# Rsqrt on GpSimd, rounding and output bias on ScalarE in a ViT layer with state-space tokenizer

### What does this kernel compute?

```python
# tokenizer, L = 512
dt = exp(log_dt); dtA = A * dt[:, None]
Ct = B[None] * C / (1.0 - dtA / 2) * dt[:, None]
dA_log = log((1.0 + dtA / 2) / (1.0 - dtA / 2))
V = exp(dA_log[:, :, None] * l)                 # l = 0..511
h = 2.0 * einsum('chn,hnl->chl', Ct, V).real

# end of the attention, D = 512, 32 heads of 16; gk, gv: 16 landmark keys and values
ga = masked_softmax(einsum('bhqd,bhkd->bhqk', q, gk) * scale, g_mask)   # e / max(sum(e), 1e-9)
out_global = einsum('bhqk,bhkd->bhqd', ga, gv)
out = (1.0 - gate) * out_local + gate * out_global
h1 = h + out @ w_out + b_out

# start of the ffn
xn = (h1 - mean) / sqrt(var + 1e-5)
xq = quantize(xn)       # blocks of 32 share an exponent, few mantissa bits
```

### What does the change do?

In the tokenizer the phase activation adds the offset of 0.25 turns (off_r) itself, as an Identity with scale and bias; a second activation over the whole chunk adds the rounding constant ROUND from a tile `big`; VectorE keeps the subtraction alone, and the sine has no bias tile.

In attention_global VectorE makes variance + eps and a first guess of the rsqrt in one instruction each, and GpSimd does the three Newton steps and the product with the mean. The clamp of the softmax sum takes its floor from a tile. The output bias is loaded as 128 equal rows, and ScalarE copies it into the PSUM bank ahead of the projection, which then only accumulates; two matmuls ahead of the loop write the two banks once. The two banks of the projection swap places, the transposes become matmuls with is_transpose that start only their first part, the block exponents of tile j-1 are made one loop step later, and on GpSimd the gated sum comes before the scaling. The weights are loaded behind the first tile's inputs.

```diff
@@ -242,9 +244,16 @@
                 if ch >= 2:
                     act.wait_ge(nf_ready, ch - 1)
                 for t in range(CH):
-                    ins = act.activation(ph[:, ch % 2, t], c("iota_a"), ACT.Copy,
-                                         scale=par[:, 1, ch * CH + t:ch * CH + t + 1])
+                    ins = act.activation(ph[:, ch % 2, t], c("iota_a"), ACT.Identity,
+                                         scale=par[:, 1, ch * CH + t:ch * CH + t + 1], bias=c("off_r"))
                 ins.then_inc(ph_ready, 1)
+
+            def rounded(ch):
+
+                act.wait_ge(ph_ready, ch + 1)
+                if ch >= 2:
+                    act.wait_ge(r_ready, ch - 1)
+                act.activation(nf[:, ch % 2], ph[:, ch % 2], ACT.Identity, bias=big[:]).then_inc(rr_ready, 1)

             def tokens(ch):

@@ -259,12 +268,14 @@
             act.wait_ge(s_xd, 4)
             act.wait_ge(s_par, 2)
             phases(0)
+            rounded(0)
             for ch in range(NCH):
                 act.wait_ge(nf_ready, ch + 1)
-                act.activation(nf[:, ch % 2], nf[:, ch % 2], ACT.Sin, scale=-TWO_PI, bias=tau[:, 0:1]
+                act.activation(nf[:, ch % 2], nf[:, ch % 2], ACT.Sin, scale=-TWO_PI
                                ).then_inc(sin_ready, 1)
                 if ch + 1 < NCH:
                     phases(ch + 1)
+                    rounded(ch + 1)
                 if ch:
                     tokens(ch - 1)
             tokens(NCH - 1)
@@ -278,6 +289,7 @@
                     n = st.mark(f(a))
                 return n

+            st.mark(dve.memset(big[:], ROUND))
             dve.wait_ge(s_act, 2)
             dt = nat[:, 0, 0, 0:2]
             hdt, ear, zr, zi = nat[:, 2, 0, 0:2], nat[:, 1], nat[:, 3], nat[:, 4]
@@ -378,10 +390,7 @@

             def fractions(ch):

-                dve.wait_ge(ph_ready, ch + 1)
-                if ch >= 2:
-                    dve.wait_ge(r_ready, ch - 1)
-                st(dve.tensor_scalar(nf[:, ch % 2], ph[:, ch % 2], c("off_r"), ROUND, ALU.add, ALU.add))
+                dve.wait_ge(rr_ready, ch + 1)
                 dve.scalar_tensor_tensor(nf[:, ch % 2], nf[:, ch % 2], ROUND, ph[:, ch % 2], ALU.subtract, ALU.subtract
                                          ).then_inc(nf_ready, 1)

@@ -1633,13 +1642,13 @@
         c = K.c
         ident = c("ident")
         w = sb("w", [P, KC, D])
-        b_row, b_tmp = sb("b_row", [1, D]), sb("b_tmp", [1, D])
-        b_parts, b3, ones3 = sb("b_parts", [1, 3, D], BF16), sb("b3", [3, D], BF16), sb("ones3", [3, P], BF16)
+        b_rows = sb("b_rows", [P, D])
         gmask = sb("gmask", [P, 2, H, NL], BF16)
         gvr = sb("gvr", [P, D])
         gkbd = sb("gkbd", [P, KC, 8, NL])
         gvbd = sb("gvbd", [P, KC, 8, DH])
         qT, gate, o, h = sb("qT", [P, 2, KC, P]), sb("gate", [P, 2, H]), sb("o", [P, 2, D]), sb("h", [P, 2, D])
+        floor = sb("floor", [P, 2 * H])
         mx, sm, sg = sb("mx", [P, 2 * H]), sb("sm", [P, 2 * H]), sb("sg", [P, 2 * H])
         p, pT = sb("p", [P, 2, D]), sb("pT", [P, 2, KC, P])
         a, a2, aT = sb("a", [P, 2, D]), sb("a2", [P, 2, D]), sb("aT", [P, 2, KC, P])
@@ -1654,13 +1663,13 @@

         ps = ctx.enter_context(nc.psum_tensor("ag_ps", [P, 7, 512], F32))
         psx = ctx.enter_context(nc.psum_tensor("ag_psx", [P, 8, P], BF16))
-        s_w, s_wl, s_b3, s_set, s_d = (sem(n) for n in ("w_in", "wl", "b3s", "set", "d"))
+        s_w, s_b, s_set, s_d, s_pl, s_bits, bias_r = (sem(n) for n in ("w_in", "b_in", "set", "d", "pl", "bits", "bias"))
         q_in, o_in, h_in, g_in, gv_in, h1_out = (sem(n) for n in ("q_in", "o_in", "h_in", "g_in", "gv_in", "h1_out"))
         gbk_r, gbd_r, s_p, sub_r, exp_r, sg_r, pt_p, pt_r, pv_p, a2_r, a_r, at_p, at_r = (sem(n) for n in (
             "gbk", "gbd", "s", "sub", "exp", "sgr", "ptp", "ptr", "pv", "a2_r", "a_r", "atp", "atr"))
-        op_p, h1_t, nm_r, xn_r, ex_r, xv_r, xq_r, xt_p, xt_r = (sem(n) for n in (
-            "op", "h1t", "nmr_r", "xnr", "exr", "xvr", "xqr", "xtp", "xtr"))
-        op_bank = (6, 2)
+        op_p, h1_t, mv_r, nm_r, xn_r, ex_r, xv_r, xq_r, xt_p, xt_r = (sem(n) for n in (
+            "op", "h1t", "mvr", "nmr_r", "xnr", "exr", "xvr", "xqr", "xtp", "xtr"))
+        op_bank = (2, 6)
         block = ctx.enter_context(nc.Block())

         def some(i):
@@ -1709,10 +1715,9 @@
             values(0)
             gates(0)
             local(0)
+            sp.dma_start(w[:], A["L0_attn_w_out"].rearrange("(c p) n -> p c n", p=P)).then_inc(s_w, 16)
+            sp.dma_start(b_rows[:], A["L0_attn_b_out"].partition_broadcast(P)).then_inc(s_b, 16)
             residual(0)
-            sp.wait_ge(s_b3, 1)
-            for k in range(3):
-                sp.dma_start(b3[k:k + 1], b_parts[0:1, k]).then_inc(s_w, 16)
             for j in range(-3, BATCH):
                 if 0 < j + 3 < BATCH:
                     gates(j + 3)
@@ -1745,11 +1750,26 @@
                     pool.wait_ge(at_p, i)
                 pool.tensor_tensor(a[:], a2[:], o[:], ALU.add).then_inc(a_r, 1)

+            ps_ = Steps(pool, s_pl)
+
+            def deviations(i):
+
+                pool.wait_ge(mv_r, i + 1)
+                for _ in range(3):
+                    ps_(pool.tensor_tensor(t1[:], y[:], y[:], ALU.mult))
+                    ps_(pool.tensor_tensor(t1[:], t1[:], ve[:], ALU.mult))
+                    ps_(pool.tensor_scalar(t1[:], t1[:], -0.5, 1.5, ALU.mult, ALU.add))
+                    ps_(pool.tensor_tensor(y[:], y[:], t1[:], ALU.mult))
+                ps_(pool.tensor_tensor(t1[:], mv[:, :, 0], y[:], ALU.mult))
+                pool.tensor_scalar(nmr[:], t1[:], -1.0, None, ALU.mult).then_inc(nm_r, 1)
+
             for j in range(-1, BATCH + 1):
+                if some(j + 1):
+                    gated_sum(j + 1)
                 if some(j - 1):
                     scaled(j - 1)
-                if some(j + 1):
-                    gated_sum(j + 1)
+                if some(j):
+                    deviations(j)

         @block.scalar
         def _(act):
@@ -1809,13 +1829,26 @@
                                          psx[:, T * KC:(T + 1) * KC], ACT.Copy)
                 ins.then_inc(xt_r, 1)

+            def bias(i, T):
+
+                if i:
+                    act.wait_ge(h1_t, 2 * i - 1 + T)
+                if T == 0:
+                    act.wait_ge(pt_r, min(i + 2, BATCH))
+                act.activation(ps[:, op_bank[T]], b_rows[:], ACT.Copy).then_inc(bias_r, 1)
+
             keys(0)
             values(0)
+            act.wait_ge(s_b, 16)
+            act.wait_ge(s_bits, 1)
             for j in range(-3, BATCH + 1):
                 if some(j + 1):
                     rows(j + 1)
                 if some(j + 2):
                     probs(j + 2)
+                if some(j + 1):
+                    bias(j + 1, 0)
+                    bias(j + 1, 1)
                 if some(j):
                     normalised(j)
                 if some(j - 1):
@@ -1830,13 +1863,10 @@
         @block.vector
         def _(dve):
             st = Steps(dve, s_set)
-            dve.memset(ones3[:], 1.0)
+            dve.memset(floor[:], EPS_SM)
             for T in range(2):
                 st.mark(dve.tensor_copy(gmask[:, T], c("gmask")[:, None, T * NL:(T + 1) * NL]
                                         .to_broadcast([P, H, NL])))
-            dve.wait_ge(s_wl, 16)
-            three_parts(nc, dve, st, b_row[:], b_parts, b_tmp[:])
-            dve.sem_inc(s_b3, 1)
             ls = Steps(dve, s_d)
             blocks = lambda x: x.rearrange("p b (k s) -> p (b k) s", s=QB)

@@ -1856,7 +1886,7 @@

                 dve.wait_ge(exp_r, i + 1)
                 ls(dve.tensor_reduce(sm[:], p[:].rearrange("p b (h l) -> p (b h) l", l=NL), AX.X, ALU.add))
-                ls(dve.tensor_scalar(sm[:], sm[:], EPS_SM, None, ALU.max))
+                ls(dve.tensor_tensor(sm[:], sm[:], floor[:], ALU.max))
                 ls(dve.reciprocal(sm[:], sm[:]))
                 dve.wait_ge(g_in, 16 * (i + 1))
                 if i:
@@ -1888,10 +1918,16 @@
             def statistics(i):

                 ls.wait(ls.n)
-                ls.mark(dve.bn_aggr(mv[:, 0], bn[:, 0]))
-                ls(dve.bn_aggr(mv[:, 1], bn[:, 1]))
-                rsqrt_steps(dve, ls, mv[:, :, 1], ve[:], y[:], t1[:])
-                dve.scalar_tensor_tensor(nmr[:], mv[:, :, 0], -1.0, y[:], ALU.mult, ALU.mult).then_inc(nm_r, 1)
+                if i:
+                    dve.wait_ge(nm_r, i)
+                for T in range(2):
+                    ls.mark(dve.bn_aggr(mv[:, T], bn[:, T]))
+                ls.wait(ls.n)
+                ls(dve.tensor_scalar(ve[:], mv[:, :, 1], EPS_LN, None, ALU.add))
+                if i:
+                    dve.wait_ge(xn_r, i)
+                dve.tensor_scalar(y[:].bitcast(U32), ve[:].bitcast(U32), -0.5, float(RSQRT_SEED), ALU.mult, ALU.add
+                                  ).then_inc(mv_r, 1)

```

(40 more changed lines are left out.)

### Where does the old version spend its time?

The page is one execution under the profiler, slowest core; times in us unless marked ns, Lnnn a source line. Parts: engine busy times, 40 slices in busy tenths (PEclk is TensorE's granted clock), DMA queues, the critical chain, the costliest instruction groups (busy, mean ns, idle before and its releaser), DMA issues. The chain is left out here.

```text
span 1857.0 us, 35063 instructions
## 1 busy us (share of the span) xinstructions
PE 1555.9 (84%) x11938; PEld 1064.3 (57%) x12036; DVE 1378.5 (74%) x2642; ACT 986.5 (53%) x2531; POOL 495.0 (27%) x359
## 2 busy tenths in 40 slices
PE   2177749999999999999587896588888599999998
PEld 2177626667667677677366784455555244454444
DVE  8999936777777777777333461489988689999997
ACT  7566427787887887887421230455554233333332
POOL 0000014454444454444200000112212123333332
PEclk8555569999999999999886657799999799999999
DMA  2022251322222222222310452454443201111111
GB/s 57 12 46 57 57 158 66 114 74 84 87 85 87 101 74 97 75 85 97 111 39 1 166 198 81 126 155 126 136 149 104 72 23 45 51 45 45 45 45 51
DMA packets 122001, 154.54 MB, mean 83 GB/s; under 512 B 52562, under 2 KB 54226, under 8 KB 121939
## 3 DMA queue, kind: packets, MB, share of 16 engines
q1 hardware_dynamic: 121938, 153.76, 25.7%
HBM read 93.95 MB, written 59.77 MB: 83 GB/s over the span
## 5 line engine op out<-in xcount | busy, mean ns | idle before, releaser
L1048 PE MATMUL al_ps<-al_w,al_xT 128*128 128x512 f32 (+2 forms) x1024 | 351.3, 497 | 0.0
L1048 PEld LDWEIGHTS al_ps<-al_w,al_xT 128*128 128x128 f32 x1024 | 192.2, 193 | 127.1 <-issue 107.3
L2089 ACT ACTIVATE ff_zT<-ff_psz 128x1024 bf16<-128x1024 bf16 x64 | 65.5, 1024 | 237.6 <-PE ff_psz L2180 237.6
L433 PE MATMUL tk_ps<-tk_w,tk_l 128*128 128x64 f32 x512 | 113.0, 422 | 92.7 <-DVE tk_w L402 54.6
L2108 POOL TENSOR_TENSOR ff_zq<-ff_z,ff_back 128x1024 bf16<-128x1024 fp8e4 x64 | 122.2, 1909 | 250.8 <-DVE ff_z L2137 250.8
L433 PEld LDWEIGHTS tk_ps<-tk_w,tk_l 128*128 128x128 f32 x512 | 110.4, 332 | 95.3 <-issue 95.3
L730 POOL TENSOR_TENSOR al_qv<-al_qv,al_qe 128x512 f32<-128x512 f32 x48 | 61.9, 1289 | 248.5 <-PE al_ps L1121 248.5
L2163 PE MATMUL ff_gate<-wgT,xqT 128*128 128x512 bf16 x496 | 121.5, 383 | 3.8 <-ACTq L107 3.0
L2188 PE MATMUL ff_acc<-wdT,ff_zT 128*128 128x512 bf16 x512 | 122.6, 383 | 2.2 <-ACT ff_zT L2089 2.2
L2163 PE MATMUL ff_up<-wuT,xqT 128*128 128x512 bf16 x481 | 120.1, 381 | 1.6
L1949 PE MATMUL ag_ps<-ag_w,ag_aT 128*128 128x512 f32 x256 | 118.4, 605 | 0.0
(11 more groups left out here) (311 smaller groups left out, 3525.4 us busy)
## 6 DMA issues: line engine op xcount, KB each, us to landing
al_hx<-h_s SPq DMA_DIRECT2D x36, 256.0 KB, 2.8
o_s<-al_o SPq DMA_DIRECT2D x32, 272.0 KB, 2.1
h_s<-tk_w SPq DMA_DIRECT2D x16, 512.0 KB, 3.8
v_s<-al_v SPq DMA_DIRECT2D x32, 256.0 KB, 2.1
k_s<-al_kT SPq DMA_DIRECT2D x32, 256.0 KB, 2.4
q_s<-al_qT SPq DMA_DIRECT2D x32, 256.0 KB, 2.6
lt_kT<-k_s SPq DMA_DIRECT2D x16, 512.0 KB, 4.9
lt_v<-v_s SPq DMA_DIRECT2D x16, 512.0 KB, 3.7
```

The source lines that it names most:

```text
L433: ins = pe.matmul(o, L[:, u, 0, t], R[:, u, t], start=True, stop=True)
L1048: ins = pe.matmul(out, xT[:, T, k], w[:, k, cols], start=False, stop=True, skip_group_check=True)
```

### What were the times without the change?

| | |
|---|---|
| median of 3 runs | 1866.25 us (1866.24 to 1870.73) |
| profiled execution | 1858.75 us, its span 1857.0 us |
| TensorE (PE) busy | 1555.9 us, 84% |
| VectorE (DVE) busy | 1378.5 us, 74% |
| ScalarE (ACT) busy | 986.5 us, 53% |
| GpSimd (POOL) busy | 495.0 us, 27% |
| mean granted clock of TensorE | 0.872 |

### What was expected?

The prediction took VectorE to bound both touched stages. From 1866 us it took 10 (tokenizer), 29 (global attention's tiles) and 2 (ahead of the first tile), giving 1825 us, range 1800 to 1848.

### What happened to the run time?

New time over old: 0.978, so faster.

The changed kernel takes 1826.76 us (median of 4 runs, 1825.07 to 1829.61), the kernel before 1868.13 us in the same comparison: ratio 0.978, 95% interval 0.976 to 0.980. That is 41 us less. The spans of the two profiled executions are 1857.0 and 1827.8 us, only 29 us apart.

What follows compares the result with a forecast made beforehand.

Steps and rivals of the forecast that it cites:

- The bound: Tokenizer and global attention: VectorE bounds both, with no gap in a 9.79 us chunk and nearly all of a 17.2 us tile.
- the wait behind GpSimd: Global attention: GpSimd's 14 steps (4.2 us) and normalisation (1.52 us) against 3.9 us of VectorE work; VectorE waits about 1.8 us.
- Tokenizer, forecast 10 us: Tokenizer: rounding (0.75 us) moves from VectorE to ScalarE, a chunk takes 9.1 us instead of 9.79, 16 x 0.65 gained.
- The condition: Tokenizer: the sixteen phase activations, each with a bias, stay near 0.25 us, so ScalarE hands over in time.
- The clamp: Global attention, softmax sum: as a tensor_tensor the clamp costs 0.22 us instead of 1.78 us, 1.55 us less.
- The tile, forecast 17.2 to 15.4 us: Global attention: VectorE's work of about 13.55 us plus the wait of about 1.8 us; 29 us gained over 16 tiles.
- TensorE's bias matmuls: Global attention: two bias matmuls of 0.39 us leave TensorE, whose busy time per tile goes from 14.35 to 13.6 us.
- the next bound: Global attention: if GpSimd's steps are cheap, TensorE's 13.6 us bound the tile and the kernel takes near 1800 us.
- Ahead of the first tile: Global attention, before its loop: dropping the split of the bias and its three small loads gives some 2 us.
- The bad case: Global attention: GpSimd's small steps cost 0.6 us, wait 6 us, tile 19.6 us, kernel 1893 us; chance of slower 0.03.

### Why was the prediction right in its size, and where its steps were wrong?

The forecast was 1825 us, within 1800 to 1848; measured were 1826.76 us. The bound was named rightly, and so was the wait behind GpSimd. That the sum came within 2 us is in part luck: some of its steps were wrong in opposite directions.

**The main cause.** In both touched stages VectorE's line sets the pace, and the change takes time off it: 0.75 us of rounding per tokenizer chunk, and in attention_global 2.1 us of rsqrt steps and 1.0 us of the clamp's wait for GpSimd per tile, against 1.3 us of new waiting for the normalised rows and 0.4 us more in the first exponent step. With the tokenizer's part alone the kernel took 1854.5 us against 1866.5, 12 us less, and the change in attention_global on top of it took off another 27.7 us.

With everything changed but the rsqrt back on VectorE the kernel took 1842.3 us, 16 us more than the changed kernel's 1826.8; in the traces 9.7 us of that lie in attention_global itself. Its move works in two ways: it takes 2.1 us of work off VectorE for a wait of 1.3 us, and it brings the exponent step behind GpSimd's addition in most tiles, so that this step takes 0.62 us in the mean and not the 1.31 us that it took in every tile with the rsqrt on VectorE.

The rsqrt's move pays only with the two changes of order beside it: with the block exponents back in their old place the kernel took 1864.6 us, with the two PSUM banks of the projection back in their old order 1856.6 us. That is no better than the 1854.5 us with the tokenizer's part alone. Each of these two, undone alone, loses more than the whole gain in attention_global, so the gain is a joint one and can't be split into shares that add up.

**Tokenizer, forecast 10 us, measured 12.4 us in the traces and 12.0 us in the timed runs.** The forecast took a chunk from 9.79 to 9.1 us; it took 9.00. The condition was that the phase activations stay near 0.25 us each with a bias. They did not: 16 took 5.41 us, 0.34 us each, for a single one went from 333 to 426 ns. ScalarE had the room, and hands over 0.2 us before VectorE asks. The Trainium skill, ScalarE: Activation LUTs, section What ACT_TABLE_LOAD costs, says that each [128,1] pointer operand adds about 93 ns to an ACTIVATE; by that rule the step up was to be had in advance, and the trace agrees (426 less 333 is 93 ns).

**The clamp, forecast to fall from 1.78 to 0.22 us by its new form.** This step was wrong. The prediction saw in its own row that the clamp ended with GpSimd's addition, and still held the form to be the cause. It takes 0.73 us, ends with a GpSimd instruction in 15 of the 16 tiles, and with the immediate put back it took 0.70 us and the kernel 1826.1 us, the same. In the one tile where GpSimd is idle it took 0.20 us in the old form and 0.23 us in the new. In the loop it got 1.0 us shorter (1.75 us to 0.73 us in the mean), as GpSimd's scaling (1.91 us) now begins together with the reduction ahead of the clamp, so less of it is left than was left of the addition. That is read from the rows; the order of GpSimd's two instructions was not put back alone. The Trainium skill, SBUF — State Buffer, section Who interferes with whom, says that a VectorE instruction with two SBUF inputs contends with a GpSimd instruction that reads SBUF, that tensor_scalar can contend when it enters a two-port mode, that the second to issue blocks until the first has ended, and that tensor_reduce never does so. By that rule no tensor_tensor of two SBUF tiles would have escaped; the traces agree for both forms, and for the reduction, which kept 1.22 us beside GpSimd.

**The first exponent step.** The prediction had no term for it. Moved behind the gating, it meets GpSimd's addition in five of 13 tiles and takes 0.62 us in the mean instead of 0.18 us. In three of the five the addition itself was late, as it began only when the load of the local output had landed. The forecast had no term for this load.

**The wait behind GpSimd, forecast 1.8 us a tile.** The sizes were close: a step every 0.27 to 0.28 us (forecast 0.3), 3.8 us for fourteen (forecast 4.2), 1.52 us of normalisation as before, and a wait of 1.1 to 1.75 us in a usual tile, 1.3 us in the mean. The forecast used the new order of exponents and gating as the cover, and that order is what makes it pay: with the exponents back in their old place the wait was 2.0 us in the mean, the clamp took 1.35 us, the small multiply of the sums with the gate, 0.22 us elsewhere, 1.25 us, and a usual tile 18.5 us.

**The tile, forecast 17.2 to 15.4 us, so 16 x 1.8.** The usual tile went from 17.2 to 15.7 us, 0.3 us worse than forecast: the clamp was 0.5 us longer than forecast, the wait a little shorter. (The additions from which the prediction took 17.2 us, at 1331.60 and 1348.80 us, are the second ones of their pairs and not the first; the length is the same.) But the usual tile is not the mean one: before, five of 13 tiles took 18.6 to 18.8 us, since TensorE's scores came late and VectorE waited for them (7.2 us in all). The means are 17.7 and 16.0 us, 1.7 us apart, 22.1 us over 13 tiles. The last tiles and the drain took 3.0 us longer; this was not forecast either. No softmax is left there to cover the rsqrt: in each of the last two tiles VectorE waited 5.5 us for the normalised rows, where it had waited 1.6 us before, and with the rsqrt back on VectorE this stretch took 43.0 us instead of 47.5.

**TensorE's bias matmuls.** The prediction took them off TensorE's 14.35 us and named 13.6 us as the next bound. With the bias back on TensorE the mean tile was 15.97 us against 15.99, so this part gains nothing: it only makes a wait longer. The kernel's time was 1824.2 us with it, against 1826.8.

**Ahead of the first tile, forecast 2 us for dropping the split of the bias.** This stretch got 4.5 us shorter, but not for that reason: with the split and its loads put back it was shorter still, 38.3 us instead of 40.7. With the rsqrt, the exponents or the banks put back it stayed at 40 to 41 us, so these are not the cause either. What remains is that the weights are now loaded behind the first tile's inputs; this was not tried alone, so it is not shown.

**The bad case.** Its terms, a tile of 19.6 us in place of 17.2 and 12 us gained elsewhere, add up to 1892 us and not 1893.

**What stays open.** The two touched stages account for 36 us in the traces, the timed medians differ by 41 us, and the untouched stages differed by 6.9 us in the other direction in this pair of traces. Over the traces of all eight kernels these stages, with the same code in each, took 1293 to 1306 us, so a difference of 10 us between two traces says nothing unless it lies in the stage that was changed. The profiled execution of before, 1858.75 us, lies 9.4 us under its median and the one after, 1829.61 us, 2.9 us over its own; these 12 us are variation between executions, and in which stages the timed ones differ the traces can't show. The kernel with the tokenizer's part alone is the best base for attention_global: 27.7 us by the medians, 22.8 us by the stage in the traces (318.9 us to 296.1), where 31 us were forecast with the stretch ahead of the first tile. The load order, the order of GpSimd's two instructions and the new form of the transposes were not tried alone.

### What carries over to other kernels?

When work leaves the engine that bounds a loop, write down what that engine does until it needs the result: here 3.9 us of cover against 5.3 us of GpSimd and ScalarE gave a gain, and the old order of the same instructions gave a loss in that stage (331.1 us against 319.6 before the change). An instruction that is much longer than its size explains should be compared, end against end, with what runs on the neighbouring engine at that moment; its form may be innocent, and every reordering moves such meetings elsewhere. Take the mean over many turns of a loop, and not one usual turn, for the base of a sum, and count the last turns by themselves, since nothing covers a wait there.

### What did the runs show of the hardware?

A 128x64 or 128x32 VectorE instruction on SBUF tiles, alone 0.18 to 0.23 us, lasts until the GpSimd tensor_tensor that is under way has ended: up to 1.89 us for the clamp before, 1.31 us in every tile for the exponent step with the rsqrt on VectorE, and 1.25 us for a two-input multiply (128x64) with the exponents in their old place. A reduction of 128x1024 kept its 1.21 to 1.22 us beside the same GpSimd instructions, and so did the gating of 128x1024, which has one of its inputs in PSUM (1.23 us).

TensorE's granted clock differs between tiles of the same loop. Before, in two windows of the same place in two tiles in a row, each behind the same wait of 2.87 us:

```profile
1332.30:1336.00 3.70, 3.52 (x34) 3.52 (x35) 3.20 (x17) 1.13 (x2) 0.00 (x0) 1.00 0.99 309
1349.50:1353.20 3.70, 3.52 (x20) 3.42 (x22) 3.06 (x16) 1.13 (x2) 0.00 (x0) 0.70 0.94 286
```

At 1.00 (2.4 GHz) the scores were ready in time; at 0.70, that is with part of the window at 1.2 GHz, VectorE waited 1.52 us for them and the tile took 18.8 us. What decides it, these runs don't show. In the kernel with the rsqrt on VectorE, where p's transposes wait for the first residual addition only and VectorE has the rsqrt ahead of the softmax, VectorE never waited for scores in these 13 tiles, and none took more than 17.4 us.
